# Edge weights and softmax sums read from PSUM, and a deeper lag behind the sums, in a four-layer graph network

### What is the reference?

```python
sim = einsum('hed,hed->eh', q[:, dst], k[:, src]) * scale
p = exp(sim - segment_max(sim, dst)[dst])            # one weight per edge and head (8 heads)
attn = p / segment_sum(p, dst)[dst]
agg = segment_sum(attn * v[:, src], dst)             # 8 heads of 32
x = layernorm(x + agg @ Wo.T + bo)
```

### Which lines change?

Two tiles move from SBUF to PSUM, and the tail gets other lags. The weights of 16 steps at a time are copied by DVE from `sims` into the first 128 words of one of the two banks that the tail later uses for its transposes (`keep`, new, 55 copies, each one chunk of 16 steps ahead). `hot` and `weigh` read them there. The reciprocals of the sums are made in the first bank of `ws_sums`, once ACT has zeroed the last bank, and `divide` reads them there. In the tail PE projects two blocks behind the transposes, not one; DVE divides ahead of the sum and not after it; and sum and moments lag by three blocks, not two. SP, ACT and POOL get no other instructions in no other order.

```diff
-def attend_first(nc, k, a, ctx, room, s_taken):
+def attend_first(nc, k, a, ctx, room, sums, s_taken, s_free):
...
-    share = room.take([P, NW, HEADS])
+    share = sums[:, 0:NW * HEADS].rearrange("p (w h) -> p w h", h=HEADS)
...
-        over(pe, (turn, 0), (project, 1))
+        over(pe, (turn, 0), (project, 2))
...
         dve.wait_ge(s_taken, NW)
+        dve.wait_ge(s_free, BANKS + NW)
...
-        over(dve, (add, 2), (divide, 0), (measure, 2), (moments, 2))
+        over(dve, (divide, 0), (add, 3), (measure, 3), (moments, 3))
...
+        side = [t[:, D:D + U * HEADS] for t in first.turned_banks]
...
+            def weights(s):
+                at = s % U * HEADS
+                return side[s // U % 2][:, at:at + QUAD * HEADS].rearrange("p (s h) -> p s h", h=HEADS)
+
+            def keep(it):
+                if it >= 2:
+                    dve.wait_ge(s_weight, (it - 1) * U)
+                    dve.wait_ge(s_side, (it - 1) * U)
+                dve.tensor_copy(side[it % 2], k.sims[:, it * U * HEADS:(it + 1) * U * HEADS]).then_inc(s_kept, 1)
...
-                dve.tensor_scalar(weighted[:, s % HALF:s % HALF + QUAD, D:], k.sims[:, s * HEADS:(s + QUAD) * HEADS].rearrange(
-                    "p (s h) -> p s h", h=HEADS), 1.0, None, ALU.mult).then_inc(s_side, QUAD)
+                dve.wait_ge(s_kept, s // U + 1)
+                dve.tensor_scalar(weighted[:, s % HALF:s % HALF + QUAD, D:], weights(s), 1.0, None,
+                                  ALU.mult).then_inc(s_side, QUAD)
...
-                weight = k.sims[:, s * HEADS:(s + QUAD) * HEADS].rearrange("p (s h) -> p s h", h=HEADS)
+                weight = weights(s)
...
+            keep(0)
             for s in range(0, STEPS, QUAD):
+                if s % U == 0 and s + U < STEPS:
+                    keep(s // U + 1)
                 hot(s)
                 weigh(s)
```

More of the change, by code:

```diff
@@ L1538, in moments @@
             dve.bn_aggr(k.moments1[:, w, :], stats[:, slot, :])
-        over(dve, (add, 2), (divide, 0), (measure, 2), (moments, 2))
-    work.load, work.tensor, work.scalar, work.vector = load, tensor, scalar, vector
+        over(dve, (divide, 0), (add, 3), (measure, 3), (moments, 3))
+    work.load, work.tensor, work.scalar, work.vector, work.turned_banks = load, tensor, scalar, vector, tps
     return work
@@ L1554, in weighted_sums @@
         sums = psum(nc, ctx, "ws_sums", [P, BANKS * BANK])
-        s_zeros, s_hot, s_weight, s_side, s_sum, s_taken, s_free = sems(
-            nc, k, *(f"ws_{n}" for n in ("zeros", "hot", "weight", "side", "sum", "taken", "free")))
+        s_zeros, s_hot, s_weight, s_side, s_sum, s_taken, s_free, s_kept = sems(
+            nc, k, *(f"ws_{n}" for n in ("zeros", "hot", "weight", "side", "sum", "taken", "free", "kept")))
         s_v = sems(nc, k, *(f"ws_v{q}" for q in range(U // 2)))
-        first = attend_first(nc, k, a, ctx, room, s_taken)
+        first = attend_first(nc, k, a, ctx, room, sums, s_taken, s_free)
+        side = [t[:, D:D + U * HEADS] for t in first.turned_banks]
         block = ctx.enter_context(nc.Block())
```

### What did one profiled run look like?

One profiled execution on the slowest core, in us unless ns is written; L12 is line 12 of the kernel. 1 busy time (PEld: TensorE's weight loads), 2 busy tenths in 40 slices (PEclk: granted clock), 3 DMA queues, 4 the chain that ended last, 5 costly groups with the idle time before them and its releaser, 6 DMA issues. The chain is left out here.

```text
span 6639.6 us, 81561 instructions
## 1 busy us (share of the span) xinstructions
PE 5309.3 (80%) x17807; PEld 3013.5 (45%) x17807; DVE 3137.8 (47%) x6860; ACT 593.5 (9%) x1592; POOL 4761.1 (72%) x4778
## 2 busy tenths in 40 slices
PE   6778887669777778457677887799899989989887
PEld 3444443545333334245555477444444444444443
DVE  2223554568777777766564366511111133333327
ACT  0000000452000000010000001300000000000014
POOL 5777776768777777777777233777777777777765
PEclk8767887989777666678887599765656699999968
DMA  5444445333999999657775187433333344444456
GB/s 151 153 153 150 154 152 160 116 102 132 312 316 313 317 315 315 217 177 257 251 253 188 47 240 200 134 104 105 104 105 104 106 133 133 134 133 134 133 115 195
DMA packets 693161, 1164.20 MB, mean 175 GB/s; under 512 B 104128, under 2 KB 490285, under 8 KB 692614
## 3 DMA queue, kind: packets, MB, share of 16 engines
q0 software_dynamic: 224288, 633.55, 31.9%
q1 hardware_dynamic: 468344, 525.21, 24.7%
q10 hardware_dynamic: 110, 0.23, 0.0%
HBM read 870.83 MB, written 287.77 MB: 174 GB/s over the span
## 5 line engine op out<-in xcount | busy, mean ns | idle before, releaser
L2192 PE MATMUL l_sums<-big 128*128 (+1 forms) x3520 | 1585.5, 542 | 189.9 <-DMA big<-x_rows,place_tab 107.0
L195 DVE TENSOR_TENSOR big<-iota_row,dst_tab 128x512 f32<-128x512 f32 x660 | 458.7, 695 | 1623.4 <-PE l_sums L2192 854.4
L1280 POOL DMA_INDIRECT bin_rows<-staging,place_tab x832 | 1002.0, 1204 | 283.2 <-issue 245.7
L2149 POOL DMA_INDIRECT big<-x_rows,place_tab x880 | 869.0, 988 | 268.3 <-issue 242.4
L1166 POOL DMA_INDIRECT big<-kv_rows,idx_tab x880 | 834.4, 948 | 283.3 <-issue 226.3
L578 POOL DMA_INDIRECT big<-in_x,big x832 | 833.2, 1001 | 269.7 <-issue 245.1
L2149 POOL DMA_INDIRECT big<-x_rows,idx_tab x832 | 799.4, 961 | 261.5 <-issue 250.0
L1220 PE MATMUL es_q<-big 128*128 x1760 | 763.3, 568 | 182.8 <-DVE big L1239 179.6
L612 PE MATMUL l_sums<-big 128*128 x1760 | 716.1, 533 | 205.6 <-SPq L137 152.5
L2192 PEld LDWEIGHTS l_sums<-big 128*128 128x128 f32 x3520 | 717.8, 243 | 348.6 <-issue 317.7
L1603 PE MATMUL ws_sums<-big 128*128 128x264 f32 x1760 | 503.5, 444 | 204.0 <-DVE big L1624 196.9
(11 more groups left out here) (299 smaller groups left out, 5282.6 us busy)
## 6 DMA issues: line engine op xcount, KB each, us to landing
v_edge<-big SPq DMA_DIRECT2D x880, 128.0 KB, 4.3
big<-v_edge SPq DMA_DIRECT2D x220, 512.0 KB
bin_rows<-big SPq DMA_DIRECT2D x110, 520.0 KB
sims<-bin_rows SPq DMA_DIRECT2D x110, 520.0 KB, 4.3
staging<-in_edges SPq DMA_DIRECT2D x104, 520.0 KB
gate_rows<-big SPq DMA_DIRECT2D x49, 512.0 KB
big<-gate_rows SPq DMA_DIRECT2D x49, 512.0 KB, 3.5
big<-kv_rows,idx_tab POOLq DMA_INDIRECT x880, 4.8
```

The source lines that it names most:

```text
L195: return dve.tensor_tensor(out, rows, columns.unsqueeze(2).to_broadcast([P, QUAD, P]), ALU.is_equal)
L1280: pool.indirect_dma_start(k.bin_rows, bass.IndirectOffsetOnAxis(ap=k.place[:, c:c + 1], axis=0), k.staging[:, g % 2, j, :], None).then_inc ...
L2149: pool.indirect_dma_start(ring[:, u, :], None, k.x3_rows, bass.IndirectOffsetOnAxis(ap=column, axis=0)).then_inc(s_row[u], 16)
L2192: pe.matmul(sums[:, bank_of(node[u] + turn, D)], onehot[:, u % HALF, :], flat[:, bass.ds(at, D)], start=False, stop=True, skip_group_check ...
```

### How long did it take before?

| | us |
|---|---|
| three runs, median | 6634.68 |
| three runs, lowest and highest | 6631.22, 6647.99 |
| the profiled execution | 6641.35 |
| its span, first to last instruction | 6639.6 |
| loop of `weighted_sums` within the span | about 2878 to 3589 |
| tail of `weighted_sums` | about 3589 to 3808 |

### What was expected?

POOL's scatters were taken to bound the loop, and PE's waits the tail. From the profiled 6641.35 us, 78 (loop) and 41 (tail) off and 1 on gave 6523, or 6516 us for the median; range 6440 to 6590.

### Did it help?

Change in run time: -2.0%.

| | before | changed |
|---|---|---|
| executions | 10 | 9 |
| median, us | 6635.85 | 6520.51 |
| lowest and highest, us | 6630.42, 6647.99 | 6468.59, 6531.71 |
| ratio, 95% interval | | 0.9804 [0.9776, 0.9833] |
| the profiled execution, us (span) | 6641.35 (6639.6) | 6472.45 (6470.7) |

The changed kernel is 2.0% faster (1.7 to 2.2% by the interval), and the median lies 4.5 us from the forecast of 6516. But the changed kernel has two times of its own, not one. So the median goes by how many executions fall into either group. The profiled one, 6472.45 us, was taken beside the nine and is of the lower group. So the kernel was run once more, without any edit, for a profile of the upper group.

A forecast was written before the change was run, and what follows sets the result against it.

The forecast's parts named there:

- What paces the loop: Loop: POOL's 471 scatters, 560.0 us busy plus 151.8 us between them, set its 711 us; SP waits 537.2 us for them.
- The hold by two SBUF operands: Loop: a DVE instruction with two SBUF operands holds a scatter's start until it ends; weighing from PSUM saves 78 of 103 us.
- Shares by count times d squared: Loop: splits the scatters' 103 us by instruction count and length squared: comparisons keep 25 us, weighings' 78 us go.
- the inference that it weighed: Loop: descriptor generation is not held by a two-SBUF-input operation, so weighings cost scatters nothing and the loop stays at 711 us.
- The loop at 633 us: Loop: POOL's own work after the change, 711 - 78 = 633 us.
- The bound by the transfers, 585 us: Loop: 562 us of DMA work at a busy share of 0.96 needs 585 us, so transfers do not bound 633.
- What the PSUM operand costs DVE: Loop: 12 ns for each of 440 instructions, 5 us; copies 11 us, or 22 with waits, hidden in DVE's idle time.
- The lags: Tail: no transpose waits for a sum; a block takes 3.48 us for 4.40, saving 41 us, bounds 0 and 95.
- A: Tail: PE's clock rises, a block takes 1.74 us and POOL ends it, 95 us saved, 6462 us; chance 0.20.
- B: Loop: its next bound, turns of SP, DVE and PE, comes sooner; half of 78 us lost, 6555 us; chance 0.17.
- C: Loop: PSUM changes nothing for POOL, held by comparison or copy; loop stays 711 us, 6594 us; chance 0.11.
- D: Loop: weighing from one repeated PSUM word takes 2.29 us, DVE becomes the bound, 6724 us; chance 0.06.

The follow-up runs named there:

- the lower group: Executions of the changed kernel near 6470 us: three of the nine first measured, 6 of 15 with the later run.
- the upper group: Executions of the changed kernel near 6524 us: six of the nine first measured, 9 of 15 with the later run.
- the first profile: The changed kernel's profiled execution taken beside the nine measured ones: 6472.45 us.
- the second profile: The changed kernel run once more without any edit: its profiled execution took 6518.55 us.
- ten matmuls: Changed kernel plus ten 256-column matmuls with unread results on PE ahead of the tail: 6463.74 us, ratio 0.9742.

### Why was the prediction right, and where its steps missed?

**What paces the loop: right.** After the change SP still waits most for scatters, and an octet takes 643.5 / 58.7 = 11.0 us instead of 12.1. The kernel before with 20 steps speaks for it too: fewer octets, a shorter loop, with the same slow scatters. It holds at the pace of 15 steps; the changed kernel with 20 has SP waiting 323.5 us for DVE and 65.1 for scatters.

**The hold by two SBUF operands: right, and shown.** The forecast left 25 us to the comparisons and took 78; measured are 22.9 us left, and 1189 - 1019 = 170 ns a scatter, over 470 scatters 80 us. That the sizes fit so well is in part luck. Shares by count times d squared give the comparisons 25 of the 103 us in the kernel before, and the pairing there has 14.3; the 22.9 of afterwards came about since comparisons, which had not changed, now lengthen 74 scatters instead of 38. As the prediction applied it to scatters, the inference that it weighed falls: scatters beside a `tensor_tensor` with two SBUF inputs were longer (1.57 us in the earlier trace rows), and clean once an operand stood in PSUM. The Trainium skill, "SBUF — State Buffer", section "Who interferes with whom", infers that such an instruction does not hold up descriptor generation. Which part of a scatter is held, the reading of its table of places in SBUF or the making of its descriptors, no run separates. That section of the Trainium skill also has it that a DVE instruction with at most one SBUF input, outside the modes that use two ports, does not contend with GpSimd, which agrees with the 969 ns of scatters once no DVE instruction of the loop had two.

**The loop at 633 us: the term was too large.** It fell by 66 and 69 us, not 78. The missing 9 to 12 us are POOL's idle time, which the prediction had carried over unchanged: 151.8 us became 163.8 in the first profile and 163.2 in the second. 2.7 us of it, in the first profile, are waits for rows that were not yet loaded. For the rest the profile shows only "issue". Most of it, 9 us, stands in four gaps of 4.4 to 4.9 us each, which were 1.9 to 3.2 us before. They stand behind the same scatters in both kernels, 112 scatters apart; their cause was not tested and stays open. DMA was 0.79 busy in the loop and is now 0.89:

```profile
3060.00:3190.00 130.00, 98.84 (x367) 72.35 (x366) 91.61 (x149) 7.62 (x20) 96.36 (x94) 0.93 0.89 280
```

**The bound by the transfers, 585 us: wrong as a number.** The loop ran in 550.8 and 497.3 us with the other pace. The prediction reckoned the transfers of the loop as fixed, yet the loads and scatters of octets move with the pace, and the share can pass 0.96. It cost the forecast nothing, since the bound was not reached.

**What the PSUM operand costs DVE: nothing.** The weighing took 1214 ns where 1223 + 12 was forecast, and L1629 183 ns where L1614 had 232. The copies took 295 ns and not 204, 16 us in sum instead of 11, within the bound of 22 and hidden as said: PE's wait for the weighing fell from 196.9 to 148.8 us.

**The lags: right in size, but the credit was too wide.** The tail lost 43 us (41 were forecast), with no idle PE and 3.47 us a block (3.48). The order gives that alone; the deeper lag adds nothing to it.

**The sum.** The second profile stands to the one before as -69 in the loop and -43 in the tail, and its time as -122.8. The 11 us left lie outside these two stretches: the loop begins 3 us earlier, and the rest, behind the tail, is of the size by which executions of one kernel differ. So the forecast's 118 us (78 + 41 - 1) stand against 112 in the stretches that it reckoned with. That the median came within 4.5 us of it is in part luck, and hangs on six of nine executions being in the upper group.

**The rivals.** A, the clock rising in the tail, was no alternative: it happens in 6 of 15 executions, beside the forecast, and then gives 6466 to 6473 where 6462 was worked out. The prediction gave each one a chance as if a kernel had one tail; the row that spoke for A and the row that spoke against it were both true. The second profile's tail was busy throughout by PE's records at a granted clock of 0.50, while the tail that ten matmuls lead into was at 1.00. By the sentence behind rival A on an array throttled until activity releases it (the Trainium skill, "TensorE: Matmul & The Clock Gate", section "What's actually happening") PE ought to have risen in every busy tail, if busy records were activity; the second profile's tail does not bear that out. B fell as it was written: SP's wait for DVE grew only from 41.3 to 74.1 us, and 66 to 69 of the 78 us came through, not half. C fell with the 1019 ns. D fell with the 1214 ns.

### What carries over to other kernels?

Where POOL issues indirect transfers one after another, look in the timeline for transfers that end a fixed time after a DVE instruction, and give each such instruction one operand in PSUM: here that was worth 67 us for one instruction of the loop and some 20 more for the other. Before making the pacing engine faster, ask whether its work must fall into this stretch: a pace of 20 steps for 15, with the same slow scatters, gave 103 us. And where two groups of times appear, look at the granted clock of the stretch in which they part, and ask what PE does just ahead of it and at its start.

### What did the runs show of the hardware?

- A scatter that is held ends 0.79 to 0.85 us after the DVE instruction that holds it, whether that is a comparison of 0.69 us, a weighing of 1.23 or the scan of 14.88. A copy of 128 words by DVE from SBUF to PSUM holds nothing visible: ten scatters of the first profile began within such a copy, and none was longer than a clean one.
- A product that reads one PSUM word 32 times over is as fast as from SBUF (1214 and 1223 ns).
- The granted clock came out at 0.50 or 1.00 for the same instructions in the same order, and kept that level from a few microseconds into the tail to its end, 160 us of PE without idle time at 0.50 in the second profile. This was not expected, and what decides it in one execution is not known.
